# Relations padded to tiles of 128, and scatter-adds released tile by tile from counts

### What is the reference?

```python
def _rgcn_conv(x, W, root, bias, src, dst, etype):
    R, N = (W.shape[0], x.shape[0])
    xW = jnp.einsum('ni,rio->rno', x, W)
    msgs = xW[etype, src]
    seg = etype * N + dst
    agg = jax.ops.segment_sum(msgs, seg, num_segments=R * N)
    cnt = jax.ops.segment_sum(jnp.ones_like(seg, dtype=x.dtype), seg, num_segments=R * N)
    agg = agg / jnp.maximum(cnt, 1.0)[:, None]
    agg = agg.reshape(R, N, -1).sum(axis=0)
    return agg + x @ root + bias
...
h = jnp.maximum(_layernorm(x, axis=-1), 0.0)
x = x + _L0_gnn_ref(h, ...)      # relu between its two layers
h = jnp.maximum(_layernorm(x, axis=-1), 0.0)
x = x + _L1_gnn_ref(h, ...)      # attention over the same edges
```

### What does the change do?

A relation is padded to whole tiles of 128: 398 tiles in 100 groups, and each tile of a group has its own relation (four register reads on TensorE per group, where there was one). Scatter-adds are tracked by tile with three semaphores in turn. SyncE now clears each tile: it waits until the tile three before has landed, then reads from a list two counts that the two tiles before must have reached; the counts ask for a landed tile where a tile opens a relation, or opens a group whose first node the group before also holds. GpSimd waits for a tile's clearance instead of a landed group. VectorE and TensorE build that list during the first dense stage. Late groups of pass 0 are two in five (40 of 100) instead of one in two (52 of 105), those of pass 1 25 of 100 instead of 26 of 105; their gathers are issued as whole groups, up to three groups ahead.

```diff
-GA = (E + R * (GRP - 1)) // GRP
+TILES = (E + R * (P - 1)) // P
+GA = -(-TILES // U)
 TA = GA * U
-LATE = [[b for b in range(GA) if b % 2 == 1], [b for b in range(GA) if b % RING == RING - 1]]
+LATE = [[b for b in range(GA) if b % 5 in (1, 3)], [b for b in range(GA) if b % RING == RING - 1]]
+AHEAD = 3
+FLIGHT = 3
...
# dst_order, vector: the counts (eq is 1 where a tile's relation differs from the one before)
+            dve.wait_ge(turned, TURNS + 9)
+            v.tensor_copy(over[:, :, 0], bank_k[0:1, 0:GA])
...
+            link(v.tensor_tensor(same[:, :, 0:1], same[:, :, 0:1], over[:, :, :], ALU.max))
+            link(v.tensor_scalar(eq, eq, 16.0, None, ALU.mult))
+            v.memset(gate_a[:, :, 0:2 * FLIGHT], 16.0)
+            for n in range(FLIGHT - 1):
+                last = v.tensor_tensor(gate_a[:, n, 2 * FLIGHT:TA], eq[:, 2 * FLIGHT:TA],
+                                       count[:, 0, 2 * FLIGHT - 1 - n:TA - 1 - n], ALU.add)
...
# rgcn_edges
+        def landed_by(tiles, m):
+            return 16 * len(range(m, tiles, FLIGHT))
...
             def _(sp):
-                for n in range(SPOOL[layer]):
-                    if n >= BACK:
-                        sp.wait_ge(hid_ready, first[kept + n - BACK] + 1)
+                def load(n):
                     sp.dma_start(back[n % BACK][:, :, :], spool[n, :, :, :]).then_inc(back_loaded[n % BACK], 16)
+                def clear(t):
+                    if t >= FLIGHT:
+                        sp.wait_ge(put[t % FLIGHT], landed_by(t - FLIGHT + 1, t % FLIGHT))
+                    if t < 2 * FLIGHT:
+                        for before in range(max(t - FLIGHT + 1, 0), t):
+                            sp.wait_ge(put[before % FLIGHT], landed_by(before + 1, before % FLIGHT))
+                    else:
+                        least = [sp.value_load(gate_a[0:1, n, t:t + 1], min_val=16, max_val=16 * TILES) for n in range(FLIGHT - 1)]
+                        for n in range(FLIGHT - 1):
+                            sp.wait_ge(put[(t - 1 - n) % FLIGHT], least[n])
+                            sp.sem_inc(passed_gate, 1)
+                    sp.sem_inc(cleared, 1)
+                for n in range(min(BACK, SPOOL[layer])):
+                    load(n)
+                for b in range(GA):
+                    if b in first[kept:] and first.index(b) - kept + BACK < SPOOL[layer]:
+                        sp.wait_ge(hid_ready, b + 1)
+                        load(first.index(b) - kept + BACK)
+                    for t in range(b * U, min((b + 1) * U, TILES)):
+                        clear(t)
...
                 def scatter(b):
                     pool.wait_ge(msg_ready, b + 1)
-                    if b > 0:
-                        pool.wait_ge(put[(b - 1) % RING], 16 * U * ((b - 1) // RING + 1))
-                    pool.sem_inc(started, 1)
-                    for u in range(U):
-                        t = b * U + u
+                    for t in range(b * U, min((b + 1) * U, TILES)):
+                        pool.wait_ge(cleared, t + 1)
+                        pool.sem_inc(started, 1)
                         nc.gpsimd.indirect_dma_start(target, bass.IndirectOffsetOnAxis(ap=put_i[:, t:t + 1], axis=0),
-                                                     msg[b % RING][:, u, :], None, compute_op=ALU.add).then_inc(put[b % RING], 16)
+                                                     msg[b % RING][:, t % U, :], None, compute_op=ALU.add).then_inc(put[t % FLIGHT], 16)
                 sent = 0
                 for b in range(GA):
-                    upto = 2 * (b + 4) if layer == 0 else b + 4
-                    while sent < min(upto, len(late) * U):
-                        gather(sent // U, sent % U)
+                    while sent < len(late) and late[sent] <= b + AHEAD:
+                        for u in range(U):
+                            gather(sent, u)
                         sent += 1
                     scatter(b)
...
# tensor, products
-                    rel = pe.value_load(rel_a[0:1, b:b + 1], min_val=0, max_val=R - 1)
+                    rel = [pe.value_load(rel_a[0:1, t:t + 1], min_val=0, max_val=R - 1) for t in range(b * U, (b + 1) * U)]
...
-                                              W[:, layer, bass.ds(rel * D, D)], start=True, stop=True)
+                                              W[:, layer, bass.ds(rel[u] * D, D)], start=True, stop=True)
```

More of the change, by code:

```diff
@@ L47 @@
 BACK = 4
+AHEAD = 3
+FLIGHT = 3
+CT = -(-TA // FLIGHT) * FLIGHT
 def gnn_program(nc, x, src, dst, etype, w_rel, roots, biases, w_gat, att, b_gat, out):
@@ L94, in gnn_program @@
         put_i = sb("put_i", [P, TA], i32)
-        rel_a = sb("rel_a", [1, GA], i32)
+        rel_a, gate_a = sb("rel_a", [1, TA], i32), sb("gate_a", [1, FLIGHT - 1, TA], i32)
         key_c = sb("key_c", [P, TC])
@@ L163, in gnn_program @@
             with (phase_semaphores(nc, ctx) as phase,
-                  dst_order(nc, phase, chain_of, ps, ident, dump, K_a, V_a, psgn, pstep, key_a, w_a, gat_i, put_i, rel_a) as order):
+                  dst_order(nc, phase, chain_of, ps, ident, dump, K_a, V_a, psgn, pstep, key_a, w_a, gat_i, put_i, rel_a, gate_a) as order):
                 dense_first(nc, phase, ps, ident, x, y_dram, root[:, 0, :], epsc, gat_i, early, spool, order)
             with phase_semaphores(nc, ctx) as phase:
-                rgcn_edges(nc, phase, ps, ident, x, y_dram, W, 0, bias_bc, epsc, key_a, w_a, gat_i, put_i, rel_a, early, spool)
+                rgcn_edges(nc, phase, ps, ident, x, y_dram, W, 0, bias_bc, epsc, key_a, w_a, gat_i, put_i, rel_a, gate_a, early, spool)
         with nc.sbuf_tensor("early_1", [P, KEPT[1] * U, D], f32) as early:
@@ L173, in gnn_program @@
             with phase_semaphores(nc, ctx) as phase:
-                rgcn_edges(nc, phase, ps, ident, y_dram, out, W, 1, bias_bc, epsc, key_a, w_a, gat_i, put_i, rel_a, early, spool)
+                rgcn_edges(nc, phase, ps, ident, y_dram, out, W, 1, bias_bc, epsc, key_a, w_a, gat_i, put_i, rel_a, gate_a, early, spool)
         with (phase_semaphores(nc, ctx) as phase,
@@ L438, in edge_keys @@
         cnt, rkey = tb("cnt", [P, R]), tb("rkey", [P, R])
-        pad, pkey = tb("pad", [P, R, U]), tb("pkey", [P, R, U])
+        pad, pkey = tb("pad", [P, R]), tb("pkey", [P, R])
         cnti, ridx = tb("cnti", [P, R], i32), tb("ridx", [P, R], i32)
@@ L476, in vector @@
             link(v.tensor_scalar(cnti[:, :], ps[0][:, 0:R], -1.0, float(1 << 20), ALU.mult, ALU.add))
-            link(v.tensor_scalar(cnti[:, :], cnti[:, :], GRP - 1, None, ALU.bitwise_and))
+            link(v.tensor_scalar(cnti[:, :], cnti[:, :], P - 1, None, ALU.bitwise_and))
             v.tensor_copy(pidxf[:, :], pidx[:, :])
-            for c in range(U):
-                wanted = v.tensor_scalar(pad[:, :, c], cnti[:, :], float(c * P), None, ALU.subtract)
-            link(wanted)
+            link(v.tensor_copy(pad[:, :], cnti[:, :]))
             link(v.tensor_copy(rkey[:, :], ridx[:, :]))
-            v.tensor_scalar(pad[:, :, :], pad[:, :, :], pidxf[:, 0:1], None, ALU.is_gt)
+            v.tensor_scalar(pad[:, :], pad[:, :], pidxf[:, 0:1], None, ALU.is_gt)
             link(v.tensor_scalar(rkey[:, :], rkey[:, :], float(1 << KSHIFT), float(NODE_PAD) - BIG, ALU.mult, ALU.add))
-            link(v.tensor_tensor(pkey[:, :, :], pad[:, :, :], rkey[:, :].rearrange("p (r o) -> p r o", o=1).to_broadcast([P, R, U]),
-                                 ALU.mult))
-            link(v.tensor_scalar(K[FIRST][:, LOADF:LOADF + R * U], pkey[:, :, :].rearrange("p r c -> p (r c)"), BIG, None, ALU.add))
+            link(v.tensor_tensor(pkey[:, :], pad[:, :], rkey[:, :], ALU.mult))
+            link(v.tensor_scalar(K[FIRST][:, LOADF:LOADF + R], pkey[:, :], BIG, None, ALU.add))
             for b in range(8):
@@ L504, in dst_order @@
 @contextmanager
-def dst_order(nc, sem, chain_of, ps, ident, dump, K, V, psgn, pstep, key_a, w_a, gat_i, put_i, rel_a):
+def dst_order(nc, sem, chain_of, ps, ident, dump, K, V, psgn, pstep, key_a, w_a, gat_i, put_i, rel_a, gate_a):
     f32, i32 = mybir.dt.float32, mybir.dt.int32
@@ L525, in dst_order, with gpsimd @@
         gat_a, put_a = tb("gat_a", [P, TA]), tb("put_a", [P, TA])
-        relf, reli = tb("relf", [1, GA]), tb("reli", [1, GA], i32)
-        asked, turned, step, compared, listed = sem("n_asked"), sem("n_turned"), sem("n_step"), sem("n_compared"), sem("n_listed")
+        relf, reli = tb("relf", [1, GA, U]), tb("reli", [1, TA], i32)
+        same, over = tb("same", [1, GA, U]), tb("over", [1, GA, 1])
+        count_i, count = tb("count_i", [1, 1, CT], i32), tb("count", [1, 1, CT])
+        asked, turned, step, compared, listed, counted = sem("n_asked"), sem("n_turned"), sem("n_step"), sem("n_compared"), sem("n_listed"), sem("n_counted")
+        def gpsimd(pool):
+            pool.iota(count_i[:, 0, :], pattern=[[16, CT // FLIGHT], [0, FLIGHT]], base=0, channel_multiplier=0).then_inc(counted, 1)
         def vector(dve):
```

(65 more changed lines are left out.)

### What did one profiled run look like?

The page is one execution under the profiler, slowest core; times in us unless marked ns, Lnnn a source line. Parts: engine busy times, 40 slices in busy tenths (PEclk is TensorE's granted clock), DMA queues, the critical chain, the costliest instruction groups (busy, mean ns, idle before and its releaser), DMA issues. The chain is left out here.

```text
span 5117.3 us, 56121 instructions
## 1 busy us (share of the span) xinstructions
PE 2846.6 (56%) x15478; PEld 2469.3 (48%) x15478; DVE 2780.5 (54%) x9226; ACT 1623.2 (32%) x3685; POOL 3452.6 (67%) x2944
## 2 busy tenths in 40 slices
PE   2446664544454446666444344434777777728886
PEld 2435653333333345656333233324666666627775
DVE  8998763333333359996332223223444444378886
ACT  2448873322332211222111111113554555500000
POOL 0005748888888877885777777776777777607776
PEclk8678887777777777878777777765555555559998
DMA  2226973333333369999333334332333333314443
GB/s 91 99 96 211 296 237 38 40 41 52 51 53 52 45 197 293 320 320 339 40 34 34 46 52 56 54 38 80 104 103 105 104 104 105 100 37 157 151 151 112
DMA packets 333687, 593.48 MB, mean 116 GB/s; under 512 B 62783, under 2 KB 173494, under 8 KB 333238
## 3 DMA queue, kind: packets, MB, share of 16 engines
q0 software_dynamic: 191552, 207.28, 22.9%
q1 hardware_dynamic: 127542, 330.43, 19.3%
q10 hardware_dynamic: 14400, 53.48, 2.6%
HBM read 334.05 MB, written 256.90 MB: 115 GB/s over the span
## 5 line engine op out<-in xcount | busy, mean ns | idle before, releaser
L1192 PE MATMUL ps<-W,e_CT 128*128 x1680 | 311.9, 343 | 1096.2 <-ACT e_CT L1163 1096.2
L1234 POOL DMA_INDIRECT s_xin<-out,s_gidx x784 | 748.4, 955 | 248.1 <-issue 226.3
L1109 POOL DMA_INDIRECT out<-e_msg,put_i x420 | 658.9, 1569 | 239.9 <-issue 227.4
L1192 PEld LDWEIGHTS ps<-W,e_CT 128*128 128x128 f32 x1680 | 265.1, 240 | 1135.4 <-issue 1135.4
L1109 POOL DMA_INDIRECT y_scratch<-e_msg,put_i x420 | 663.7, 1580 | 142.2 <-issue 130.8
L1186 PE MATMUL ps<-e_Sw,e_hid 128*128 128x512 f32 (+3 forms) x1680 | 558.6, 479 | 3.9 <-DVE e_Sw L1140 3.9
L1441 POOL DMA_INDIRECT out<-g_msg,g_pidx x392 | 390.1, 995 | 252.2 <-DVE g_msg L1481 141.3
L1140 DVE TENSOR_SCALAR e_Sw<-ps,key_a,w_a 128x512 f32<-128x512 f32 (+1 forms) x840 | 454.9, 604 | 160.4 <-PE ps L1177 160.1
L1186 PEld LDWEIGHTS ps<-e_Sw,e_hid 128*128 128x128 f32 x1680 | 341.0, 215 | 212.1 <-issue 149.3
L1266 DVE TENSOR_TENSOR s_hid<-s_xin,bias_bc 128x1024 f32<-128x1024 f32 x98 | 121.2, 1236 | 509.1 <-DMA s_xin<-out,s_gidx 509.1
L780 POOL DMA_INDIRECT early<-in_x,gat_i x80 | 77.2, 965 | 431.8 <-DVE gat_i L537 407.7
(11 more groups left out here) (279 smaller groups left out, 7186.0 us busy)
## 6 DMA issues: line engine op xcount, KB each, us to landing
d_xin<-in_x SPq DMA_DIRECT2D x98, 512.0 KB, 4.8
y_scratch<-d_yo SPq DMA_DIRECT2D x98, 512.0 KB
d_xin<-y_scratch SPq DMA_DIRECT2D x98, 512.0 KB
d_rin<-in_x SPq DMA_DIRECT2D x98, 512.0 KB, 6.4
out<-d_yo ACTq DMA_DIRECT2D x98, 512.0 KB, 7.0
o_scratch<-s_xin SPq DMA_DIRECT2D x98, 256.0 KB, 2.1
g_scratch<-s_gout SPq DMA_DIRECT2D x98, 256.0 KB, 2.9
g_gin<-g_scratch SPq DMA_DIRECT2D x98, 256.0 KB, 2.8
```

The costliest lines, as they stand in the source:

```text
L1109: nc.gpsimd.indirect_dma_start(target, bass.IndirectOffsetOnAxis(ap=put_i[:, t:t + 1], axis=0), msg[b % RING][:, u, :], None, compute_op=A ...
L1192: mm = nc.tensor.matmul(ps[4 + s % 2][:, u * P:(u + 1) * P], CT[s % 2][:, u, :], W[:, layer, bass.ds(rel * D, D)], start=True, stop=True)
L1234: nc.gpsimd.indirect_dma_start(xin[s][:, side * U + u, :], None, rows, bass.IndirectOffsetOnAxis(ap=gidx[s][:, side, u:u + 1], axis=0)).th ...
```

### How long did it take before?

| what | value |
|---|---|
| profiled execution, its span | 5119.09 us, 5117.3 us |
| GpSimd busy over the span | 3452.6 us (67%) |
| TensorE busy, VectorE busy over the span | 2846.6 us (56%), 2780.5 us (54%) |
| edge pass 0, first to last scatter-add start | 768.0 to 1828.9 us |
| edge pass 1, first to last scatter-add start | 2440.3 to 3465.3 us |
| 1000 to 1400 us (pass 0): busy GpSimd, TensorE, VectorE, ScalarE | 327.62, 190.94, 140.97, 118.54 us |
| 2900 to 3400 us (pass 1): busy GpSimd, TensorE, VectorE, ScalarE | 369.72, 218.80, 143.90, 88.28 us |

### Did it help?

The edit saved 2.9% of the run time.

The changed kernel takes 4970.32 us (median of four runs, 4966.59 to 4981.31) against 5121.38 us; the ratio is 0.9708, 95% interval 0.9691 to 0.9725, some 150 us less. The forecast was 4,920 us, with a range of 4,885 to 4,990.

A forecast was written before the change was run, and what follows sets the result against it. GpSimd's issuing of scatter-adds and gathers was taken to bound both edge passes. 5,121 - 89 - 134 + 8 = 4,906 us, plus 14 us for imperfect overlap, gave 4,920 us, between 4,885 and 4,990 us.

The forecast's parts named there:

- GpSimd's issuing paces the passes: Both edge passes: 1.86 to 1.92 us a scatter-add, 1.28 a gather; fewer issues give about 975 and 895 us.
- The waits go: Edge passes: the wait per group goes, except at tiles opening a relation or sharing a node; 116 us stood in pass 1.
- The remaining waits: Edge passes: some 15 held tiles a pass, 2.5 to 3 us each, leave 25 to 30 us a pass.
- Half hidden by gathers: Edge passes: gathers hide half the waits of some 15 held tiles a pass, 2.5 to 3 us each.
- Three in flight hide a landing: Edge passes: three scatter-adds in flight hide a 4.1 us landing if SyncE adds under about 1.5 us.
- The start of pass 0: First dense stage's end: moved gathers and stores cost GpSimd about 41 us, 44 us idle there; 8 us charged, with VectorE's list work.
- The register reads on TensorE: Edge passes: four register reads on TensorE fit its slack.
- The margin of 14 us: Whole kernel: 14 us added to the summed 4,906 us for imperfect overlap.

The follow-up runs named there:

- the release alone: Changed kernel with relations padded to 512 again, keeping the clearing by tile and two late groups in five; 5071.88 us, ratio 0.9897 to the kernel before.

### Why was the prediction right, and where it missed?

**GpSimd's issuing paces the passes: right, and the main cause of the gain.** The forecast took the two edge passes for a row of GpSimd's indirect DMAs, some 1.86 us a scatter-add and 1.28 us a gather, and priced the change by their number. Between the first and last scatter-add, GpSimd's busy time and the 0.3 us ahead of each instruction fell by 168.4 us: 22 scatter-adds fewer in each pass, 48 gathers fewer in pass 0 and 4 in pass 1. The kernel got some 150 us faster (4970.3 us against 5121.4, ratio 0.9708). Neither part does this by itself: with padding to 128 alone the kernel took 5063.8 us, with the clearing by tile and the moved gathers alone, padded to 512, 5071.9 us.

**The waits go: mostly wrong as a gain.** The forecast had the group waits leave pass 1 and some 25 to 30 us of waits remain in each pass. Measured, waits went from 9.8 to 52.9 us in pass 0 and from 107.2 to 77.6 us in pass 1: 13.5 us more in all. In pass 0 the old group wait was hidden behind two gathers ahead of nearly each group; in pass 1 one gather stood there, and about 1 us of wait per group was left. What the release does is let those gathers leave, or be issued four at a time: with the group wait put back alone, the kernel took 5216.1 us, slower than before the change, since the 61 and 75 groups without gathers ahead then stand idle for some 2.6 to 2.75 us ahead of their first scatter-add. With spread gathers that loss would be smaller; how much was not run.

**The remaining waits were mis-sized; this is the term that failed.** The forecast put 25 to 30 us of waits into each pass; 52.9 and 77.6 us were measured. Its estimate of 15 tiles a pass that open a relation or share a node with the group before, and so are held until the tiles before have landed, was right, and their price near 2.5 us too. "Half hidden by gathers" held roughly for pass 0 (9 of 15 wait, 22.0 us) and failed in pass 1, where all 15 wait (38.0 us), as only one group in four has gathers ahead and none of those opens with a held tile. Left out was the start, where tiles 1 to 5 of a pass wait for each forerunner to land: 11.4 and 11.6 us. Letting them go like the others took 24.0 us off the kernel, to 4946.3 us.

**Three in flight hide a landing: wrong for want of slack.** The forecast took a scatter-add to land 4.1 us after its issue and SyncE to be free to add 1.5 us. A scatter-add lands 3.3 us after its issue, and SyncE read two counts only after that landing, so that 2.08 us passed to the next issue: 5.38 us of the 5.58 that three issues take. A landing later by more than 0.2 us, or a slower release, then held up a tile. Such waits are 19.5 us in pass 0 and 28.0 us in pass 1, of which 15.9 and 22.0 us stand behind landings of 3.8 us or more; the forecast had 14 us for all such things. With the same reads moved ahead of the wait, 0.98 us pass from a landing to the issue, these waits fall to 1.2 and 2.8 us, and the kernel took 4923.3 us. That this is next to the 4,920 forecast is chance, as the held tiles and the one-by-one start still cost there what the forecast left out.

Many late landings come from SyncE's own loads of spooled rows: one that landed after 4.3 us had such a load started 1.0 us behind its issue. The Trainium skill, "DMA: Bandwidth & Descriptors", section "Issuing engines are not separate DMA queues", says that transfers started by different engines run on the same 16 DMA engines and interleave there. The trace agrees: with three quarters of the later loads left out, 16 scatter-adds of pass 1 landed after 3.8 us or more instead of 39, and the kernel took 4952.9 us.

**The start of pass 0: right in size, the cause open.** The moved gathers were expected to use up idle time at the end of the first dense stage and cost 8 us there. The pass starts 8.6 us later, but 17.5 of the 44.4 idle us are left, so GpSimd's time alone does not explain it. The start follows the number of gathers in that stage: 2.0 us earlier with padding alone (12 fewer than before), 17 us later with the release alone (40 more), 8.6 us later here (28 more). What the pass then waits for was not isolated. The register reads on TensorE did not show as a pace of the passes: GpSimd's idle time that ended with a finished message (ScalarE's e_msg, which follows TensorE's product) is 7.1 and 8.8 us ahead of the scatter-adds, 5.8 and 6.1 us before the change.

**Left out:** the second dense stage, between the last scatter-add of pass 0 and the first of pass 1, became 8.0 us shorter (611.4 to 603.4 us); it has 16 gathers fewer. It goes with the padding, as it is 603.4 us with padding alone and 616.2 us with the release alone; with the further edits tried, none of which touches this stage, it was 598.6 to 606.1 us, so a few us of it are scatter.

The added terms: the passes were forecast at 975 and 895 us and took 988 and 943, so the forecast was 61 us too short. It also took the passes of before for 1,064 and 1,029 us, where first to last start is 1,061 and 1,025 us, so it counted 68 us too much gain. The waits account for the 61 us: they were some 27 and 50 us larger than forecast, while the rest of the passes, forecast at 949 and 867 us, came out at 935 and 865 us (eight gathers of pass 0 stand ahead of its first scatter-add). The margin of 14 us and the 8 us won between the passes, which the forecast did not have, took part back and leave the measured time 50 us above the forecast. That it still lies inside the range is in part luck.

### What carries over to other kernels?

Where one engine's issuing sets the pace, count its instructions first, and look at what hides a wait: taking away a hidden wait wins nothing until the work that hid it has moved elsewhere. Work out the chain of a release (landing, reads, clearance, next issue) against the issues that it may span, and let the releasing engine read what it needs before it waits. Price the start of a pass too: five tiles that went one by one cost over 11 us a pass here, half as much as the nine held tiles of pass 0.

### What did the runs show of the hardware that was not expected?

- Two register reads of SBUF by SyncE, placed behind a landing, came with 2.08 us from there to the next scatter-add; placed ahead of it, with 0.98 us. So the two reads with what goes with them take about 1.1 us. The trace shows 0.27 us (median) for a read itself and 0.57 us from the first read of a tile to the second.
- A scatter-add shows 1.55 us on GpSimd and lands after 3.3 us. The Trainium skill, "Perfetto Trace Analysis", section "DMA Instruction — SWDGE (GPSIMD)", says that the end which the profiler reports is that of writing the descriptors, not of moving the data; the trace agrees, with 1.55 us beside 3.3. Whoever takes the shown end for the landing prices each wait 1.7 us too low.
- Some waits in pass 1, with 0.84 to 0.96 us of idle time, recur at multiples of 48 tiles (tiles 141, 189, 333, 381) with a landing of 3.2 to 3.4 us three tiles before. SyncE is not what is late there, as its increments show: the first one below belongs to the tile that GpSimd issued at 1246.65, the second to tile 141.

```profile
L1131 SPq EVENT_SEMAPHORE  x1: 17/17/17, 1245.8 to 1245.8; - x1
...
L1131 SPq EVENT_SEMAPHORE  x1: 17/17/17, 2697.1 to 2697.1; - x1
...
2698.68 1.56 POOL L1158 DMA_INDIRECT out<-e_msg,put_i  x1 [0.84 <-issue]
```

From the increment to the issue it is 0.8 us at the first tile and over 1.5 us at tile 141 and the other three. With the reads first the slack hides this at these tiles. What holds GpSimd there is open.
